# Posting the sums of a graph network kernel once per quad of chunks

**Trace summary.** The page is one execution under the profiler, slowest core; times in us unless marked ns, Lnnn a source line. Parts: engine busy times, 40 slices in busy tenths (PEclk is TensorE's granted clock), DMA queues, the critical chain, the costliest instruction groups (busy, mean ns, idle before and its releaser), DMA issues. The chain is left out here.

```text
span 3149.2 us, 49065 instructions
## 1 busy us (share of the span) xinstructions
PE 2372.8 (75%) x16450; PEld 1811.1 (58%) x16450; DVE 2206.5 (70%) x4504; ACT 1571.2 (50%) x4501; POOL 2058.4 (65%) x2003
## 2 busy tenths in 40 slices
PE   1777689889888799865667788888873777777772
PEld 1677688878887688853344344444432555555551
DVE  9999888878887698842235688888879634434437
ACT  0454466656665566633333455545534555555544
POOL 1010377777777777777773677777756577777772
PEclk7999899988999799965558899999996877778775
DMA  2001011111112411122225677777770233333352
GB/s 62 1 1 43 18 45 46 45 47 46 46 47 45 50 46 45 46 65 51 52 54 83 187 213 208 209 207 210 209 152 12 68 105 106 106 106 106 106 96 57
DMA packets 114124, 271.18 MB, mean 86 GB/s; under 512 B 33519, under 2 KB 50646, under 8 KB 113878
## 3 DMA queue, kind: packets, MB, share of 16 engines
q0 software_dynamic: 89088, 245.53, 32.0%
q1 hardware_dynamic: 24790, 22.50, 2.2%
HBM read 251.48 MB, written 16.42 MB: 85 GB/s over the span
## 5 line engine op out<-in xcount | busy, mean ns | idle before, releaser
L367 POOL DMA_INDIRECT rows_near<-table_a,s_idx_S x464 | 535.4, 1154 | 227.6 <-issue 112.1
L991 DVE TENSOR_TENSOR work<-work,bank 128x129 f32 (+2 forms) x928 | 390.4, 421 | 302.4 <-PE bank L688 202.0
L367 POOL DMA_INDIRECT rows_near<-table_b,s_idx_D x464 | 495.7, 1068 | 141.4 <-issue 109.1
L367 POOL DMA_INDIRECT rows_near<-table,s_idx_S x464 | 446.9, 963 | 154.7 <-issue 124.6
L367 POOL DMA_INDIRECT given<-table,s_idx_S x464 | 447.1, 963 | 141.3 <-issue 125.2
L688 PE MATMUL bank<-rows_near,oh 128*128 128x129 f32 x1856 | 383.6, 341 | 179.1 <-ACT rows_near L474 145.6
L674 PE MATMUL bank<-scratch 128*128 128x224 bf16 (+1 forms) x2520 | 403.5, 271 | 108.8 <-DVE scratch L966 77.5
L793 PE MATMUL bank<-scratch,oh 128*128 128x512 f32 x928 | 444.3, 623 | 19.2 <-DVE scratch L1148 19.1
L674 PE MATMUL bank<-rows_near,sort_ring 128*128 128x224 bf16 (+1 forms) x2520 | 398.9, 268 | 71.2 <-ACT sort_ring L465 42.7
L688 PEld LDWEIGHTS bank<-rows_near,oh 128*128 128x128 f32 x1856 | 295.1, 228 | 255.1 <-ACT rows_near L474 188.6
L563 ACT ACTIVATE e_att<-lrelu 128x32 f32<-128x32 f32 (+1 forms) x232 | 50.4, 217 | 602.5 <-DVE lrelu L1137 602.5
(11 more groups left out here) (191 smaller groups left out, 4480.6 us busy)
## 6 DMA issues: line engine op xcount, KB each, us to landing
rows_near<-table_a,s_idx_S POOLq DMA_INDIRECT x464, 2.7
rows_near<-table_b,s_idx_D POOLq DMA_INDIRECT x464, 2.7
rows_near<-table,s_idx_S POOLq DMA_INDIRECT x464, 3.6
given<-table,s_idx_S POOLq DMA_INDIRECT x464, 3.6
table<-scratch SPq DMA_DIRECT2D x25, 260.0 KB, 2.3
table<-scratch SPq DMA_DIRECT2D x25, 128.5 KB, 2.6
xs<-in_x SPq DMA_DIRECT2D x1, 3072.0 KB
out_x<-scratch SPq DMA_DIRECT2D x24, 128.0 KB, 1.7
```

The costliest lines, as they stand in the source:

```text
L367: nc.gpsimd.indirect_dma_start(out=to, out_offset=None, in_=table[:, :], in_offset=bass.IndirectOffsetOnAxis(ap=s_idx[order][:, c:c + 1], ...
L991: v.tensor_add(a, a, psum).then_inc(sum_free[o], 1)
```

**Timings so far.**

- median of 3 runs: 3152.69 us (3147.14 to 3155.94)
- profiled execution: its own time: 3150.99 us
- its span: 3149.2 us
- busy: PE (TensorE): 2372.8 us, 75%
- busy: VectorE (DVE): 2206.5 us, 70%
- busy: ScalarE (ACT): 1571.2 us, 50%
- busy: GpSimd (POOL): 2058.4 us, 65%
- 464 gathers, first layer, first direction: 535.4 us busy, mean 1154 ns
- 464 gathers, first layer, second direction: 495.7 us busy, mean 1068 ns
- 928 gathers of the attention layers: 446.9 + 447.1 us busy, mean 963 ns

**Computes.**

```python
h = relu(layernorm(x))
# first layer: weighted neighbour means, one direction for each half of the features
x_fwd = segment_sum(edge_weight[:, None] * h[dst, :128], src, N) / clip(deg_src, 1)[:, None]
x_bwd = segment_sum(edge_weight[:, None] * h[src, 128:], dst, N) / clip(deg_dst, 1)[:, None]
x = x + concatenate([x_fwd, x_bwd], -1)
h = relu(layernorm(x))

def gat(x, W, b, a, g, beta, concat):        # heads: 8 of width 64; output layer: 1 of width 256
    h = x @ W.T + b
    score = (h @ a[:d])[src] + (h @ a[d:])[dst]
    e = exp(-leaky_relu(score, 0.2))
    y = segment_sum(e[:, None] * h[dst], src, N)
    y = layernorm(y) * g + beta
    return elu(y) if concat else y

heads = concatenate([gat(h, ..., concat=True) for each of 8 heads], 1)
out = x + elu(gat(heads, W_out, ..., concat=False))
```

**Patch.** In the first layer TensorE raises `chunks_summed` by 4 after the last chunk of a quad, where it raised it by 1 after each chunk, and GpSimd waits once per quad for the whole quad in its slots. In the attention layers TensorE raises `sum_ready` by 2 after the second group of a quad, where it raised it by 1 after each group. In layer 2 GpSimd waits once per quad, for both groups. VectorE's and ScalarE's waits are as they were; VectorE's wait for the first group of a quad is now met when the second is done.

```diff
 def gather_layer0(phase, order, table):
     for c in range(CHUNKS):
         if c in CUT:
             pool.wait_ge(edges_sorted, phase * 2 + CUT.index(c) + 1)
-        pool.wait_ge(chunks_summed, phase * CHUNKS + c + 1)
+        if c % QUAD == 0:
+            pool.wait_ge(chunks_summed, phase * CHUNKS + c + QUAD)
         gather(table, rows0[:, c % SLOTS, 0:HALF], order, c)

 def gather_layer1(o, table, width):
 ...
         elif c >= SLOTS:
-            pool.wait_ge(sum_ready[o], (c - SLOTS) // GP + 1)
+            if c % QUAD == 0:
+                pool.wait_ge(sum_ready[o], (c - SLOTS + QUAD) // GP)

 # sum_rows, TensorE, first layer
-                nc.tensor.matmul(sum0(g), oh[:, slot, :], rows0[:, slot, :],
-                                 start=(k % GP == 0), stop=(k % GP == GP - 1)).then_inc(chunks_summed, 1)
+                last = nc.tensor.matmul(sum0(g), oh[:, slot, :], rows0[:, slot, :],
+                                        start=(k % GP == 0), stop=(k % GP == GP - 1))
+            last.then_inc(chunks_summed, QUAD)

 # sums, TensorE, attention
                 mm = nc.tensor.matmul(bank[4 + u % 2 * 2 + k // GP][:, 0:width], lanes, rows,
                                       start=(k % GP == 0), stop=(k % GP == GP - 1))
-                if k % GP == GP - 1:
-                    mm.then_inc(sum_ready[o], 1)
+            mm.then_inc(sum_ready[o], QUAD // GP)
```

**Predicted.** GpSimd's back-to-back gathers were taken to bound all four passes over the edges. The terms summed as 0 - 0 + 0, no change: 3152 us, range 3143 to 3162, with chance 0.85 of staying within 0.3%.

**Effect.** The kernel needs nearly the same time, 0.15% more.

| | before | after |
|---|---|---|
| median | 3151.8 us (3147.14 to 3157.03, 40 runs) | 3156.86 us (3149.97 to 3165.86, 40 runs) |
| ratio | 1 | 1.0015, 95% interval 1.001 to 1.002 |
| profiled execution: its own time | 3150.99 us | 3163.17 us |
| its span | 3149.2 us | 3161.3 us |
| 464 gathers, first layer, first direction | 535.4 us | 534.9 us |

What follows compares the result with a forecast made beforehand.

Steps and rivals of the forecast that it cites:

- GpSimd sets the pace and never waits for the sums: All four edge passes: the 0.3 us before each gather belongs to the gather, so removing waits gives nothing back.
- The fear that beside the sorting the later, coarser wait would use up the ring of slots: Beside the sorting, TensorE a quad late: each of 116 quads holds its gathers about 0.8 us, 3245 us; slower's chance 0.09.
- that the post of four costs nothing on TensorE: TensorE's matmuls: fewer semaphore updates, saved on matmuls following each other without a gap, off the pace; effect 0.
- that GpSimd's pace is fixed as long as it doesn't wait: All four edge passes: no gather starts later than 0.3 us after the one before, whichever releaser is named; no change.
- that the first group's later post costs nothing in the attention layers: Attention layer 1: VectorE adds a quad's first group 2.9 us after all its sums ended, so posting later costs nothing.

**Why the prediction was wrong.**

**What it said and what came.** It said no change, 3152 us. Measured were 3156.86 us against 3151.8, a ratio of 1.0015 (1.001 to 1.002), a small slowdown beyond its interval.

**Right: GpSimd sets the pace and never waits for the sums.** The prediction read this from 0.3 us of idle time before each gather. After the change the 464 gathers of the first layer's second direction still have 141.4 us of idle time before them, 0.305 us each. The fear that beside the sorting the later, coarser wait would use up the ring of slots was rightly given little weight: from 600 to 1300 us no wait of GpSimd is over 0.3 us after the change either. In attention layer 2 a slot is still summed 8.1 us before it is gathered into again.

**Wrong: that the post of four costs nothing on TensorE.** The prediction counted fewer semaphore updates as a saving off the path, on matmuls that follow each other without a gap. Beside the sorting they do. In the first layer's last 256 gathers, which have hardly any sorting beside them, each chunk's matmuls wait for ScalarE's rows (0.56 us in the quad shown, before), so whatever stands between the rows and the last chunk's weight load delays the post. And the program has 464 more semaphore instructions, one for each quad. When the last matmul of a chunk posts by more than 1, the wait for that chunk's rows is no longer part of the weight load but an instruction of 51 ns ahead of it. In that stage the median time from ScalarE's scaled rows to the load of a quad's last chunk went from 51 to 113 ns. With the same posts once per quad but by 1, the instructions were gone, and the kernel took 3146.29 us against 3146.09 of the kernel before on that chip, ratio 1.0000 (0.9991 to 1.0009). The Trainium skill, in Perfetto Trace Analysis, section Identifying Dependency Chains, says that semaphore instructions may be put ahead of an instruction that waits on several engines; the traces show such instructions, and also that the size of the post can bring one. The Trainium skill, in TensorE: Matmul & The Clock Gate, section The cost: per-tile semaphore tail, has the posts of small matmuls packed into the array serialize at about 26 ns each, so that one post on the last of them saves time; no run here shows that saving: beside the sorting, a quad's 8 matmul passes take 1.06 us with four posts and 1.06 us with one.

**Wrong, and the main cause of the time that was found: that GpSimd's pace is fixed as long as it doesn't wait.** The prediction looked at the gaps between gathers and not at their length. A gather takes 0.94 us, but longer if VectorE is making a one-hot matrix when it is due. VectorE makes the one-hot of the first layer after the adds that TensorE's post of a quad releases. With the post 62 ns later, one-hots reach further over the start of the next gather: in the last 256 gathers of the first layer's second direction 19 of 61 one-hots start over 900 ns after a gather does, where 13 did. The drawn-out part of these gathers, their time over 945 ns, is 8.6 us on average in three kernels with the old delay (8.1 to 9.0) and 11.1 us in six with 62 ns more (9.9 to 12.2). That is 2.5 us of the 4.7, and 2.1 of it lie in gathers that began while a one-hot ran. A gather takes longer by what the one-hot still has to run at its start, less 0.13 us: so it was, within 0.02 us, for all 344 gathers of that stage, in eleven traces, whose one-hot had started at least 39 ns ahead and had over 0.15 us left.

It follows the delay and not the change: with nothing but idle waits put ahead of the last chunk, 124 ns of delay gave 12.2 us and 335 ns gave 13.0 us. In that last one the gain over 124 ns is small. The 12 one-hots that start between 1100 and 1200 ns after a gather cost the next one 0.47 us each, but of the 9 that start later still 4 are only 20 to 37 ns ahead of the next gather and draw it out by nothing.

The Trainium skill, in SBUF — State Buffer, section SBUF: two separate sides, says that VectorE with two inputs in SBUF and a GpSimd operation that reads SBUF share a pair of ports, and that whichever starts first has it for the whole instruction while the other is blocked. The one-hot has both inputs in SBUF, a gather reads its row numbers from there, and the trace agrees where the one-hot started first: a gather took 1.42 us where the one-hot had started 0.08 us ahead of it. It doesn't agree where the gather started first: one-hots that started up to 0.25 us after a gather's start took their usual 0.69 us beside it. There the measurement decides. VectorE's adds, which read a bank of PSUM, drew out no gather of the stage by themselves.

**Wrong, and small: that the first group's later post costs nothing in the attention layers.** Within a layer that holds; in attention layer 1 VectorE adds a quad's groups 2.9 us after its last sum, before and after the change. But the last quad has no next quad's messages ahead of its adds. There the last add ended 1.28 us after the last matmul in attention layer 1 and 0.57 us in layer 2, and with a post per quad it ended 1.73 and 1.20 us after it, in each of the four kernels that had this post: 0.45 + 0.63 = 1.1 us at the two ends of layers, where nothing follows that could hide it. (Three kernels with the old posts had 0.83 us in layer 1, so it may be 1.5 us.)

**The sum.** 2.5 + 1.1 = 3.6 us are found, of 4.7 us with an interval of 3.2 to 6.3. What is left is inside that. A simple price per added instruction is refuted: with three times as many of them (1392) and no post later otherwise, the kernel took 3146.61 us, a ratio of 1.0008 (0.9996 to 1.002), not 1.0045. Its gathers were drawn out by 11.2 us in the stage above, as much as the change's: the instructions on a quad's other chunks added nothing there.

**What stays open.** The attention layers' part of the change alone took 1.0013 (1.0004 to 1.0022), of which the late adds are 0.0004; the rest may be chance or may be there. The gathers of the attention layers don't tell: their drawn-out part was 16.8 us before, 19.9 us after, 16.6 us with that part alone, and from 13.4 to 19.3 us in the other kernels, in no order of what was changed. Whether gathers are drawn out more beside the sorting too can't be read: in the first 208 gathers of the second direction the drawn-out part was 48.7, 49.0 and 51.1 us in the three kernels with the old delay, a spread as wide as the effect looked for.

**What to carry to other kernels.**

Before taking posts away, count the instructions: here a post by 4 brought an instruction that a post by 1 does not, and a semaphore that counts quads gives the coarser post without it. When one engine sets the pace without ever waiting, look at how long its instructions take beside what the others do, not only at the gaps; a delay off the path can still move another engine's work into their way. And a wait that is hidden in the steady run comes out at the last turn of each loop.

**What the hardware showed that was not expected.**

The cost of an overlap between a one-hot of 0.69 us and a gather of 0.94 us depends on who starts first. A one-hot that started up to 700 ns after a gather cost that gather nothing and the next one nothing, though it ran beside the gather; one that was still running when a gather started drew it out, by 0.15 us if it had started 0.41 us ahead, 0.24 us at 0.32 us, and 0.48 us at 0.08 us. That is what the one-hot had left to run, less 0.13 us, in 344 gathers out of 344. With a lead of 37 ns or less it turned round, in all seven cases: the gather took its usual 0.94 us and the one-hot 0.72 to 0.76 us in place of 0.69. The adds before the one-hot, which read PSUM, drew out none. So where a one-hot reaches over a gather's start, each ns that it comes later is a ns of GpSimd's time, although the delay arose on an engine that was waiting most of that time.
